# Attention inner loop: PSUM banks redistributed, one head an activation, heads and maximum pieces reordered

**Trace summary.** How to read it: one execution, slowest core, us unless ns; L and a number is a source line. 1 busy time by engine, 2 the same in 40 slices (tenths; PEclk the granted TensorE clock), 3 DMA queues, 4 the chain that set the end, 5 groups by cost and what they waited for, 6 DMA issues and landing times. The chain is left out here.

```text
span 4828.4 us, 60763 instructions
## 1 busy us (share of the span) xinstructions
PE 4411.3 (91%) x23704; PEld 2084.6 (43%) x23704; DVE 3411.1 (71%) x6121; ACT 2620.7 (54%) x3001; POOL 172.1 (4%) x180
## 2 busy tenths in 40 slices
PE   5899999879999897999988989969999996999998
PEld 2333333434444473444444446633333333444447
DVE  5699999558888555988852202349999955888864
ACT  2277777517777631777742211116777761677764
POOL 0000000000000101000010000010000011000002
PEclk8599999969999996999999999969999996999999
DMA  5400000150000005000000010070000006000001
GB/s 166 82 12 11 9 11 8 44 99 12 15 12 12 22 31 96 12 15 12 12 11 0 0 50 1 11 135 8 12 8 11 12 5 125 8 15 12 14 6 37
DMA packets 80384, 141.54 MB, mean 29 GB/s; under 512 B 16689, under 2 KB 34674, under 8 KB 77951
## 3 DMA queue, kind: packets, MB, share of 16 engines
q1 hardware_dynamic: 76116, 133.85, 12.0%
q10 hardware_dynamic: 3982, 3.80, 0.2%
HBM read 94.97 MB, written 42.64 MB: 28 GB/s over the span
## 5 line engine op out<-in xcount | busy, mean ns | idle before, releaser
L854 DVE TENSOR_REDUCE at_mpart<-at_mxp 128x1 f32<-128x512 f32 x4352 | 2715.7, 683 | 350.7 <-PE at_mxp L737 350.5
L826 ACT ACTIVATE at_probs<-at_scores 128x1024 f32<-128x1024 f32 (+1 forms) x2272 | 2199.0, 1021 | 805.8 <-PE at_scores L751 797.4
L737 PE MATMUL at_mxp<-kst,qst 49*128 49x512 f32 x4352 | 1779.5, 471 | 191.2 <-PEq L468 120.9
L737 PEld LDWEIGHTS at_mxp<-kst,qst 49*128 49x128 f32 x4352 | 749.5, 195 | 1511.0 <-DVE at_mpart L854 1247.5
L762 PE MATMUL at_acc<-at_probs,at_vst 128*32 128x512 f32 (+1 forms) x9088 | 1220.7, 609 | 3.2 <-ACT at_probs L826 2.8
L751 PE MATMUL at_scores<-qst,kst 51*128 51x512 f32 (+1 forms) x4544 | 1119.7, 431 | 13.5 <-ACT at_probs L826 13.1
L751 PEld LDWEIGHTS at_scores<-qst,kst 51*128 51x128 f32 (+1 forms) x4544 | 544.2, 185 | 172.6 <-ACT at_probs L826 113.0
L762 PEld LDWEIGHTS at_acc<-at_probs,at_vst 128*32 128x32 f32 (+1 forms) x9088 | 179.3, 108 | 276.1 <-issue 263.4
L1445 PE MATMUL ex_pu<-attn,ew_w 128*128 128x512 f32 x384 | 165.5, 592 | 0.0
L991 DVE RECIPROCAL op_rd<-op_po 128x16 f32<-128x16 f32 x80 | 18.7, 234 | 196.5 <-PE op_po L944 196.5
L818 ACT COPY at_vst<-at_scores 128x256 f32<-128x256 f32 (+1 forms) x71 | 26.5, 373 | 230.3 <-PE at_scores L770 230.3
(11 more groups left out here) (190 smaller groups left out, 3048.6 us busy)
## 6 DMA issues: line engine op xcount, KB each, us to landing
qst<-q_parts SPq DMA_DIRECT2D x480, 64.0 KB, 2.3
q_parts<-pj_parts SPq DMA_DIRECT2D x40, 512.0 KB, 3.8
k_parts<-pj_parts SPq DMA_DIRECT2D x34, 512.0 KB, 5.6
kst<-k_parts SPq DMA_DIRECT2D x72, 200.1 KB, 11.4
kst<-k_parts SPq DMA_DIRECT2D x48, 256.0 KB, 15.0
ew_w<-in_L_xcond_e_w SPq DMA_DIRECT2D x3, 1024.0 KB
qst<-m_scratch SPq DMA_DIRECT2D x160, 8.0 KB
x_sb<-in_x ACTq DMA_DIRECT2D x1, 2048.0 KB, 29.9
```

What stands on the lines that cost most here:

```text
L737: last = pe.matmul(mxp[:, n % 3, 0:width], qst[rows, u % QRING, i, qt * P:(qt + 1) * P], kst[rows, g, i, key:key + width], start=True, sto ...
L826: nc.scalar.activation(probs[0:r, G % 2, 2 * half:2 * half + 2, :], scores[0:r, 2 * half:2 * half + 2, :], ACT.Exp, scale=1.0 / DH ** 0.5) ...
L854: nc.vector.reduce_max(mpart[:, u % 2, e, i * QT + qt, part:part + 1], mxp[:, n % 3, 0:whole[part][1]], AX).then_inc(s_mt.sem, 1)
```

**Starting point.**

| what | value |
|---|---|
| time, median of 3 runs | 4841.23 us (4838.47 to 4842.3) |
| profiled execution, its own time | 4830.26 us |
| span of the profile | 4828.4 us |
| TensorE (PE) busy | 4411.3 us, 91% |
| VectorE (DVE) busy | 3411.1 us, 71% |
| ScalarE (ACT) busy | 2620.7 us, 54% |
| mean granted TensorE clock | 0.932 |
| maximum reductions of 512 keys | 4352, 2715.7 us |
| exponentials of two heads | 2272, 2199.0 us |

**Task.**

```python
scale = 1.0 / math.sqrt(HEAD_DIM)
scores = jnp.einsum('bqhd,bkhd->bhqk', q, k) * scale
w = jax.nn.softmax(scores, axis=-1)
out = jnp.einsum('bhqk,bkhd->bqhd', w, v)
```

**Patch.** The maxima get four PSUM banks and the scores three, instead of three and four. Each head's scores have their own activation and their own signal, and heads take the three banks in turn. In a step the order on TensorE becomes: a head, two pieces, two heads, the remaining pieces, the fourth head, the weighted sum. The first head uses the other half of the rows than the first piece. A head's scores wait for the activation of the head three before it. The value projection ahead of the loop uses three banks instead of four.

```diff
@@ -680,14 +680,15 @@
         m.uid += 1
         sb = lambda n, s, t=F32: ctx.enter_context(nc.sbuf_tensor(f"at{m.uid}_" + n, s, t))
 
+        order = []
         vst = sb("vst", [P, NT, NH, 2 * DH])
         probs = sb("probs", [P, 2, HG, CH])
         mpart = sb("mpart", [P, 2, HALVES, HP * QT, NP])
         mmax = sb("mmax", [P, 2, HALVES, HP * QT])
         mparts = sb("mparts", [items, 2, PARTS, P], F32R)
-        scores = ctx.enter_context(nc.psum_tensor(f"at{m.uid}_scores", [P, 4, CH], F32))
+        scores = ctx.enter_context(nc.psum_tensor(f"at{m.uid}_scores", [P, 3, CH], F32))
         acc = ctx.enter_context(nc.psum_tensor(f"at{m.uid}_acc", [P, CH], F32))
-        mxp = ctx.enter_context(nc.psum_tensor(f"at{m.uid}_mxp", [P, 3, CH], F32))
+        mxp = ctx.enter_context(nc.psum_tensor(f"at{m.uid}_mxp", [P, 4, CH], F32))
         block = ctx.enter_context(nc.Block())
 
         @block.sync
@@ -720,10 +721,10 @@
             def take_piece(n):
 
                 what, u, *at = stream[n]
-                pe.wait_ge(s_mt.sem, s_mt.at(n - 2))
+                pe.wait_ge(s_mt.sem, s_mt.at(n - 3))
                 if what == "turn":
                     pe.wait_ge(s_nm.sem, s_nm.at(u + 1))
-                    last = pe.transpose(mxp[0:items, n % 3, 0:P], mmax[:, u % 2, :, :].rearrange("p e n -> p (e n)"),
+                    last = pe.transpose(mxp[0:items, n % 4, 0:P], mmax[:, u % 2, :, :].rearrange("p e n -> p (e n)"),
                                         m.ident[:, :])
                 else:
                     i, qt, part, e = at
@@ -734,28 +735,28 @@
                         pe.wait_ge(s_k[g // 2].sem, s_k[g // 2].at(KLOAD))
                     if what == "part":
                         key, width = whole[part]
-                        last = pe.matmul(mxp[:, n % 3, 0:width], qst[rows, u % QRING, i, qt * P:(qt + 1) * P],
+                        last = pe.matmul(mxp[:, n % 4, 0:width], qst[rows, u % QRING, i, qt * P:(qt + 1) * P],
                                          kst[rows, g, i, key:key + width], start=True, stop=True)
                     else:
                         for t in range(QT):
-                            last = pe.matmul(mxp[:, n % 3, t * rest:(t + 1) * rest],
+                            last = pe.matmul(mxp[:, n % 4, t * rest:(t + 1) * rest],
                                              qst[rows, u % QRING, i, t * P:(t + 1) * P],
                                              kst[rows, g, i, rest_key:nk], start=True, stop=True)
                 last.then_inc(s_mx.sem, 1)
 
-            def score(U, s, j):
+            def score(U, s, j, h):
                 G = U * KT + s
                 r = tile_rows(nk, s)
                 rows = slice(HALF_ROWS * (j % HALVES), HALF_ROWS * (j % HALVES) + KROWS)
-                pe.wait_ge(s_p.sem, s_p.at(2 * (G - 1) + j // 2 + 1))
-                return pe.matmul(scores[0:r, j, :], kst[rows, U % NG, j // 2, s * P:s * P + r],
+                pe.wait_ge(s_p.sem, s_p.at(h - 2))
+                return pe.matmul(scores[0:r, h % 3, :], kst[rows, U % NG, j // 2, s * P:s * P + r],
                                  qst[rows, U % QRING, j // 2, :], start=True, stop=True)
 
             def weigh(G):
                 U, s = divmod(G, KT)
                 g = U % NG
                 r = tile_rows(nk, s)
-                pe.wait_ge(s_p.sem, s_p.at(2 * G + 2))
+                pe.wait_ge(s_p.sem, s_p.at(HG * (G + 1)))
                 if s == 0:
                     pe.wait_ge(s_acc.sem, s_acc.at(U))
                 for j in range(HG):
@@ -764,10 +765,10 @@
                 last.then_inc(s_av.sem, 1)
 
             def project_v(t):
-                pe.wait_ge(s_tk.sem, s_tk.at(t - 3))
+                pe.wait_ge(s_tk.sem, s_tk.at(t - 2))
                 r = tile_rows(nk, t)
                 for k in range(KD):
-                    last = pe.matmul(scores[0:r, t % 4, 0:D], v_src[:, k, t * P:t * P + r], vw[:, k, :],
+                    last = pe.matmul(scores[0:r, t % 3, 0:D], v_src[:, k, t * P:t * P + r], vw[:, k, :],
                                      start=(k == 0), stop=(k == KD - 1))
                 last.then_inc(s_pr.sem, 1)
 
@@ -783,23 +784,22 @@
             if vb is not None:
                 pe.wait_ge(s_vb.sem, s_vb.at(KT))
             pe.wait_ge(s_ones.sem, s_ones.at(1))
-            n = FIRST
+            n, h = FIRST, 0
             for G in range(NU * KT):
                 U, s = divmod(G, KT)
                 end = min(FIRST + (G + 1) * PER_UNIT // KT, len(stream))
                 if s == 0:
                     pe.wait_ge(s_mi.sem, s_mi.at(32 * (U + 1)))
-                for pair in range(HP):
-                    other = 1
-                    if n < end:
+                odd = 1
+                if n < end and stream[n][0] != "turn":
+                    odd = 1 - stream[n][-1]
+                for j, pieces in ((odd, 2), (1 - odd, 0), (2 + odd, end), (3 - odd, 0)):
+                    score(U, s, j, h).then_inc(s_st.sem, 1)
+                    order.append(j)
+                    h += 1
+                    for _ in range(min(pieces, end - n)):
                         take_piece(n)
-                        other = 1 - stream[n][-1] if stream[n][0] != "turn" else 1
                         n += 1
-                    score(U, s, 2 * pair + other)
-                    score(U, s, 2 * pair + 1 - other).then_inc(s_st.sem, 1)
-                while n < end:
-                    take_piece(n)
-                    n += 1
                 if G:
                     weigh(G - 1)
             weigh(NU * KT - 1)
@@ -815,16 +815,15 @@
             for t in range(KT):
                 r = tile_rows(nk, t)
                 act.wait_ge(s_pr.sem, s_pr.at(t + 1))
-                nc.scalar.copy(vst[0:r, t, :, 0:DH], scores[0:r, t % 4, 0:D].rearrange("p (h e) -> p h e", e=DH)
+                nc.scalar.copy(vst[0:r, t, :, 0:DH], scores[0:r, t % 3, 0:D].rearrange("p (h e) -> p h e", e=DH)
                                ).then_inc(s_tk.sem, 1)
             for G in range(NU * KT):
                 U, s = divmod(G, KT)
                 r = tile_rows(nk, s)
                 act.wait_ge(s_av.sem, s_av.at(G - 1))
-                for half in range(2):
-                    act.wait_ge(s_st.sem, s_st.at(2 * G + half + 1))
-                    nc.scalar.activation(probs[0:r, G % 2, 2 * half:2 * half + 2, :],
-                                         scores[0:r, 2 * half:2 * half + 2, :], ACT.Exp,
+                for h in range(HG * G, HG * G + HG):
+                    act.wait_ge(s_st.sem, s_st.at(h + 1))
+                    nc.scalar.activation(probs[0:r, G % 2, order[h], :], scores[0:r, h % 3, :], ACT.Exp,
                                          scale=1.0 / DH ** 0.5).then_inc(s_p.sem, 1)
                 if s == 0 and U:
                     save_acc(U - 1)
@@ -839,10 +838,10 @@
                     dve.wait_ge(s_mx.sem, s_mx.at(n + 1))
                     if u > 1:
                         dve.wait_ge(s_mo.sem, s_mo.at(16 * (u - 1)))
-                    nc.vector.tensor_scalar(mparts[:, u % 2, 0, :], mxp[0:items, n % 3, 0:P], -1.0, None, ALU.mult
+                    nc.vector.tensor_scalar(mparts[:, u % 2, 0, :], mxp[0:items, n % 4, 0:P], -1.0, None, ALU.mult
                                             ).then_inc(s_m1.sem, 1)
                     dve.wait_ge(s_m1.sem, s_m1.at(u + 1))
-                    nc.vector.scalar_tensor_tensor(out=mparts[:, u % 2, 1, :], in0=mxp[0:items, n % 3, 0:P], scalar=-1.0,
+                    nc.vector.scalar_tensor_tensor(out=mparts[:, u % 2, 1, :], in0=mxp[0:items, n % 4, 0:P], scalar=-1.0,
                                                    in1=mparts[:, u % 2, 0, :].bitcast(F32), op0=ALU.mult,
                                                    op1=ALU.subtract).then_inc(s_mt.sem, 1)
                     continue
@@ -851,11 +850,11 @@
                     dve.wait_ge(s_nm.sem, s_nm.at(u - 1))
                 dve.wait_ge(s_mx.sem, s_mx.at(n + 1))
                 if what == "part":
-                    nc.vector.reduce_max(mpart[:, u % 2, e, i * QT + qt, part:part + 1], mxp[:, n % 3, 0:whole[part][1]],
+                    nc.vector.reduce_max(mpart[:, u % 2, e, i * QT + qt, part:part + 1], mxp[:, n % 4, 0:whole[part][1]],
                                          AX).then_inc(s_mt.sem, 1)
                 else:
                     nc.vector.reduce_max(mpart[:, u % 2, e, i * QT:(i + 1) * QT, part],
-                                         mxp[:, n % 3, 0:QT * rest].rearrange("p (t n) -> p t n", n=rest),
+                                         mxp[:, n % 4, 0:QT * rest].rearrange("p (t n) -> p t n", n=rest),
                                          AX).then_inc(s_mt.sem, 1)
                 if n + 1 == (starts + [turns[NU - 1]])[u + 1]:
                     dve.wait_ge(s_mt.sem, s_mt.at(n + 1))
```

(6 more changed lines are left out.)

**Effect.** The edit cost 1.8% of the run time.

The changed kernel took 4920.26 us (median of 4, 4914.15 to 4947.84) beside 4839.94 us for the kernel before: a ratio of 1.0177, 95% interval 1.0159 to 1.0195. It is slower by about 80 us. The profiled execution took 4918.97 us, with a span of 4917.1 us against 4828.4; its mean granted TensorE clock was 0.911 against 0.932.

A forecast was written before the change was run, and what follows sets the result against it. The prediction took TensorE's ordered loop to bound each step, falling from 2.70 to 2.61 us; gains of 46 and about 55 us over 1136 steps, summed as 100 to 105, gave 4735 us, range 4665 to 4805.

The forecast's parts named there:

- one loop bounds every step: In all 1136 steps, the loop of TensorE's ordered stream, not VectorE's throughput, bounds a step.
- gain 0.09 us: Gain per step: 46 us over 512 steps of 2048 keys, about 55 us over 624 of 1601 keys.
- the loop through a reduction: TensorE's loop before the change: the fourth piece waits for the first piece's reduction; 0.53 + 0.75 + 0.43 + 0.99 = 2.70 us.
- The forecast step of 2.61 us: Step after the change: 0.53, exponential about 0.59, signal 0.07, then 0.43 + 0.99.
- the new loop: With three score banks, the fourth head's scores wait for the same step's first head's exponential; a step is 2.61 us.
- ScalarE could set a step of 2.80 us: Rival: single-head activations with waits come only every 0.70 us; kernel about 4920 us; chance given for slower overall, 0.09.
- 0.53 was taken over from piece to reduction: First term of the loop, from the first piece's load at 400.22 to its reduction's start at 400.75, kept after the change.
- the 100 to 105 forecast: Whole-kernel gain in us: 46 from steps of 2048 keys plus about 55 from steps of 1601 keys.

**Why the prediction was wrong.**

**Main cause.** The change makes the kernel about 80 us slower because of the last 16 to 19 steps of each of the five attentions, where the maxima are done. With three banks for four heads, the fourth head must wait there for the first head's exponential of the same step. That makes a step 2.67 us where it was 2.01 us, paced by a ScalarE at work almost without a break (3.77 us of each 4.02). TensorE, left with fewer matmuls in the same time, is granted half its clock (0.50, which is 1.2 GHz), so a step becomes 4.13 us. These last steps together went from 189 to 323 us, while the steps with pieces gained 45. With a fourth bank lent to the scores in the tails alone, the kernel took 4795.02 us, 0.84% under the kernel before, and the tails 195 us. With filler matmuls there and the wait kept, it took 4844.46 us and the tails 247: about 58 us of the 134 are the wait and 76 the clock.

**That one loop bounds every step: wrong, and the step that failed.** The prediction took one ordinary step for all 1136 and let each gain 0.09 us. It never looked at the 86 steps without maximum pieces. There the old bound was not the loop through a reduction, since there is none, but ScalarE, at 2.01 us a step. The forecast step of 2.61 us, right or not, is a loss of 0.60 us there, 86 times, or about 52 us. The change did more than replace one loop of 2.70 us by a slightly shorter one; it also put the new loop into 86 steps that had been shorter than either.

**That the clock could be left out: wrong.** The forecast named no price for the clock. In the first tail of the changed kernel, TensorE was busy 4.0 to 4.15 us of each 5 before the fall, against 4.46 to 4.76 in the first tail of the kernel before, which kept 1.00. The kernel before with one such wait added in its tails, and nothing else, fell to 0.56 in its first tail and took 5032.81 us. The Trainium skill ("TensorE: Matmul & The Clock Gate", section "What's actually happening") says that a gate sets the array's clock by how busy it has been, and lists two states, 1.2 and 2.4 GHz. The trace agrees on the two levels: in these tails it shows 1.00 and 0.50, and values between only over a fall or a rise. It agrees on the direction too, as the fillers kept the clock up; that busy time alone decides is not shown, since the kernel before had a fall of its own, about 3 us long, in its second tail.

**That the reduction leaves the loop and the first exponential takes its place: right.** In an ordinary step of the changed kernel the fourth head waits for that exponential: its load is listed with a wait for ScalarE of 0.47 us.

**The length of that loop: 2.61 forecast, 2.67 measured.** The term missed is the way from the first load to the start of the exponential, 0.60 us, where 0.53 was taken over from piece to reduction. That leaves 0.03 of the 0.09 us in an ordinary step. All steps with pieces together gained 45 us, against the 100 to 105 forecast. So the forecast of 4735 us would have been missed without the tails too: with a fourth bank in them the kernel took 4795 us, inside the stated range, but with less than half of the forecast gain.

**That ScalarE could set a step of 2.80 us and the kernel take 4920: the time came true, the mechanism did not.** The rival was that single-head activations come only every 0.70 us. Four of them take 2.07 us of a step of 2.67. With the activations of the kernel before split into single heads, and nothing else, the time was 4847.65 us, 10 more than without. By the Trainium skill ("VectorE: DVE Perf Modes", the section on the TRN2 errata) an estimate for ScalarE reading PSUM, 172 cycles and one for each column at 1.2 GHz, is 570 ns for 512 columns and 997 for 1024; the traces show 602 and 1021, and the measurement decides. A number that fits is no proof of its cause.

**Left open.** Why the exponential starts 0.60 us after its scores' load, while a reduction started 0.53 us after its piece's in the kernel before, was not tried. Nor was what exactly lets the clock fall: at the half clock the changed kernel's TensorE is busy 4.36 to 4.68 us of each 5 in the first tail, about as much as the kernel before at the full clock, and stays at 0.50.

**What to carry to other kernels.**

Before a steady step is multiplied by its count, look at the first and last steps of each loop, where part of the work is missing: another engine may bound them, and a new wait that costs nothing elsewhere is paid there in full. When a wait leaves TensorE idle in a stretch that has little spare work, read the granted clock of that stretch, as it can cost more than the wait (here about 76 us beside 58). A buffer whose user has finished (here the maxima's banks in the tails) can be lent to whoever waits.

**What the runs showed of the hardware.**

The clock fell with no long pause of TensorE. In the last steps of each attention of the changed kernel, at the full clock, its matmuls stood idle for 0.51 to 0.54 us at a time, once a step of 2.67 us. In four attentions no longer pause came just before the fall; in the first, one of 0.79 us did. The fall came about 12 to 32 us after the last maximum, with the same work in every step, and the clock then stayed at 0.50 until that attention's steps were done. Four matmuls more in each such step, at no cost to its length, kept the clock at 1.00 in four of the five attentions and made the kernel 76 us faster; in the fifth the clock fell before the first of them ran and came back about 13 us later, while they ran.
